# The last quarter of a key bank is loaded at loop step 19 instead of 16

**Profiler page.** One profiled execution on the slowest core, in us unless ns is written; L12 is line 12 of the kernel. 1 busy time (PEld: TensorE's weight loads), 2 busy tenths in 40 slices (PEclk: granted clock), 3 DMA queues, 4 the chain that ended last, 5 costly groups with the idle time before them and its releaser, 6 DMA issues.

```text
span 213.3 us, 5771 instructions
## 1 busy us (share of the span) xinstructions
PE 197.2 (92%) x2383; PEld 154.3 (72%) x2383; DVE 152.5 (71%) x271; ACT 151.1 (71%) x257; POOL 132.6 (62%) x106
## 2 busy tenths in 40 slices
PE   6889999999998998799999999999889899899973
PEld 6655557877876775587787968986468588899961
DVE  2689887766958486462978762778954888999853
ACT  2588788888979685564766699795454489859730
POOL 1139898799999999877772999009443217400650
PEclk9999999999999999999999999999979999999998
DMA  6993999999999999999978994398497600600001
GB/s 181 326 440 123 174 210 153 230 153 239 219 225 219 257 195 230 190 206 175 197 101 278 387 377 145 130 384 277 135 367 289 197 3 3 200 5 3 3 0 52
DMA packets 68602, 40.92 MB, mean 192 GB/s; under 512 B 54664, under 2 KB 64608, under 8 KB 68448
## 3 DMA queue, kind: packets, MB, share of 16 engines
q1 hardware_dynamic: 68576, 40.56, 75.4%
HBM read 26.66 MB, written 0.26 MB: 126 GB/s over the span
## 4 chain that ended last, share of the span: by engine, by line
PE 51%; DMA 13%; POOL 10%; DVE 9%; issue 8%; ACT 5%; SPq 2%; POOLq 0%; ACTq 0%
PE ps L610 16%; PE ps L645 12%; DMA region_t<-region 6%; PE ps L798 5%; DMA region_k<-in_L_ffn_w_dram 5%; POOL region_t L537 4%; PE ps L759 3%; PE ps L713 3%; DMA region_a<-in_L_xattn_Wq_dram 3%; POOL region_k L495 3%; PE ps L547 2%; POOL region_x L499 2%; DVE wo_sb L1138 2%; DVE region_a L1138 2%; DVE nmax L1303 2%
## 5 line engine op out<-in xcount | busy, mean ns | idle before, releaser
L1303 DVE TENSOR_REDUCE nmax<-ps 128x1 f32<-128x1024 f32 x32 | 39.0, 1220 | 20.1 <-PE ps L610 20.1
L645 PE MATMUL ps<-region_t,region_c 128*128 128x128 f16 x768 | 47.6, 219 | 3.2 <-DMA region_t<-region 1.7
L645 PEld LDWEIGHTS ps<-region_t,region_c 128*128 128x128 f16 x768 | 45.0, 98 | 7.0 <-DMA region_t<-region 3.1
L610 PE MATMUL ps<-region_x,region_q 128*128 128x512 f16 x192 | 46.5, 379 | 0.3 <-DVE region_q L1138 0.2
L465 POOL TENSOR_TENSOR region<-region_p,region 128x1024 f16<-128x1024 f32 x19 | 40.6, 2143 | 8.8 <-ACT region L962 8.6
L977 ACT ACTIVATE region_p<-ps,nbias 128x1024 f32<-128x1024 f32 x32 | 35.8, 1119 | 13.5 <-DVE nbias L1305 13.4
L610 PEld LDWEIGHTS ps<-region_x,region_q 128*128 128x128 f16 x192 | 17.3, 98 | 17.6 <-issue 1.3
L1140 DVE TENSOR_TENSOR region_t<-ps,region_t 128x512 f16<-128x512 f32 x34 | 22.1, 685 | 9.7 <-ACT region_t L923 4.9
L537 POOL TENSOR_TENSOR region_t<-region_t 128x272 f16<-128x272 f32 x12 | 12.9, 1093 | 22.0 <-ACT region_t L1106 20.6
L962 ACT CAST region<-region_p 128x1024 f16<-128x1024 f32 x18 | 18.8, 1046 | 5.7 <-DMA region_t<-region 4.0
L923 ACT CAST region_t<-ps 128x512 f16<-128x512 f32 x26 | 13.9, 586 | 6.3 <-PE ps L547 6.3
(11 more groups left out here) (210 smaller groups left out, 389.6 us busy)
## 6 DMA issues: line engine op xcount, KB each, us to landing
region<-in_L_ffn_w_dram SPq DMA_DIRECT2D x4, 1024.0 KB, 9.3
region_k<-in_L_ffn_w_dram SPq DMA_DIRECT2D x4, 1024.0 KB, 8.9
region_q<-in_L_ffn_w_dram SPq DMA_DIRECT2D x4, 1024.0 KB, 11.6
region_c<-in_L_ffn_w_dram SPq DMA_DIRECT2D x3, 1024.0 KB, 4.9
ctx_in<-in_ctx_dram SPq DMA_DIRECT2D x4, 512.0 KB, 5.4
region_k<-in_L_attn_v_dram SPq DMA_DIRECT2D x1, 2048.0 KB, 11.9
region<-in_L_attn_k_dram SPq DMA_DIRECT2D x4, 512.0 KB, 5.0
region_a<-in_L_xattn_Wq_dram SPq DMA_DIRECT2D x2, 512.0 KB, 5.5
```

Source lines behind the costliest of these rows:

```text
L610: mm = pe.matmul(score_ps(g)[:, half * BANK:(half + 1) * BANK], qt[:, qw, b, 2 * t:2 * t + 2, :], ctxT[:, b % 2, cw, half * BANK:(half + 1 ...
L645: mm = pe.matmul(bank(1, PV)[:, q * P:(q + 1) * P], ctx_sb[:, b, cw, c], pT[:, g % TURNED, pw, c, :], start=(c == 0 and cw + pw == 0), sto ...
L1303: dve.tensor_reduce(nmax[:, g:g + 1], score_ps(g), AX.X, ALU.max, negate=True).then_inc(nmax_ok, 1)
```

**Timings so far.**

- median of 3 runs: 215.37 us (213.56 to 216.42)
- profiled execution, its own time: 215.1 us
- its span: 213.3 us
- TensorE busy (matmul): 197.2 us, 92%
- VectorE busy: 152.5 us, 71%
- ScalarE busy: 151.1 us, 71%
- GpSimd busy: 132.6 us, 62%
- granted TensorE clock, mean: 0.988
- the dynamic DMA queue's packets: 75.4% of 16 engines' span
- transposes into region_t (tiles), 19 of them: median 4.9 us from issue to landing
- loads of the bank's keys, 4 of 512 KB: median 5.0 us from issue to landing

**Reference program.**

```python
h = layernorm(x)
q = (h @ Wq).heads(16);  k = (ctx @ Wk).heads(16);  v = (ctx @ Wv).heads(16)
x = x + (softmax(q @ k.T / 8) @ v) @ Wo + bo                  # cross-attention
s = layernorm(x) @ bank_k.T                                   # 256 tokens x 2048 keys
x = x + gelu(s / norm(s) * sqrt(2048)) @ bank_v               # bank
x = x + experts(layernorm(x))     # 8 experts, each takes its top 17 tokens of every batch
```

**Patch.** The load of piece 3 of the keys stands behind tile 19's transpose in SyncE's order, no longer behind tile 16's. The step at which the piece is split and transposed (24) is as before.

```diff
-        k_load_at = {5: 0, 8: 1, 11: 2, 16: 3}
+        k_load_at = {5: 0, 8: 1, 11: 2, 19: 3}
```

**Predicted.** TensorE was taken to set the pace in the attention loop, with the 16 DMA engines full too. The sum was 215.37 - 1.7 = 213.7 us; the prediction was 213.9 us, range 212.0 to 216.0.

**Effect.** The edit saved 0.9% of the run time.

The kernel with the load at step 19 takes 212.33 us (median of 20 runs, 211.87 to 214.06). The ratio is 0.991, with a 95% interval of 0.989 to 0.993: 1.8 us or 0.9% faster.

What follows compares the result with a forecast made beforehand.

Steps and rivals of the forecast that it cites:

- That wait as the gain: Attention loop, tile 17's product: TensorE's 1.73 us wait for its transpose goes, and the kernel gains 1.7 us.
- What the load cost: issue or bytes: SyncE's queue at tile 17's transpose: it goes in about 1.1 us sooner and no longer shares the engines with 512 KB.
- The landing at 84 us: Attention loop: tile 17's transpose, with the load three tiles later, was expected to land at about 84 us.
- No slack behind the wait: TensorE has nothing idle from the wait to the loop's end, so the gain carries to tile 26's transpose, issued at 106.78.
- What could be given back: Tile 20's transpose, behind the load, can spare a few microseconds of about 13; the keys arrive at 92 us, just in time.
- The strongest way to the other side: Load lands 3 us late, ScalarE and SyncE stand behind it, experts' weights come 3 us late; kernel takes about 216.7 us.

**Why the prediction was right.**

The main cause of the 1.8 us is that tile 17's transpose no longer lands late: the 512 KB of keys, which went through the DMA engines just ahead of it, had made TensorE stand still 1.73 us for it in a stretch with no later wait to absorb that.

**That wait as the gain.** The prediction named the one wait of TensorE for a transpose on the chain that ended last, 1.73 us (1.85 in a second trace), and took it as the sum: 1.7 us. Measured are 1.8 us (ratio 0.991, interval 0.989 to 0.993), and 1.91 us between two fixed points of the loop in the traces. With the load left out altogether the kernel gained 2.0 us (interval 0.982 to 0.997 of the time before), and in the loop as much as with the load at step 19: 35.69 and 35.68 us from tile 12's product to tile 26's transpose, against 37.59 before. The predicted range of 212.0 to 216.0 us would have held the kernel before (214.14 us) as well; it is the wait and the runs that bear the account out, and not the range.

**What the load cost: issue or bytes.** The prediction gave both, about 1.1 us of SyncE's time and the shared engines. The bytes are the larger part. With 8 KB left at step 16 and the rest moved, the transpose still went in at 79.4 us, and the kernel gained 1.6 us all the same. With all 512 KB issued 1.8 us ahead of the old moment by ScalarE, no load standing ahead of the two transposes there in SyncE's order, tile 16 was 0.8 us late for TensorE and the kernel gained only 0.9 us. The Trainium skill states the rule in "DMA: Bandwidth & Descriptors", section "Issuing engines are not separate DMA queues": loads started by any engine run on the same 16 DMA engines and interleave. The trace agrees: the transpose beside ScalarE's load flew 6.2 us, where it had flown 4.3. The two costs were not separated beyond this: 0.3 us for the issue alone and 0.8 us for the bytes from the other queue do not add up to the 1.9 us by which tile 17's product came later before the change.

**The backlog ahead, which the prediction left out.** It looked at the keys' load alone. With that load left at step 16 and the 1024 KB of Wo moved from step 14 to 19, SyncE's entries behind Wo's old place, up to tile 17's transpose, went in up to 3.4 us sooner and TensorE's wait was gone too, although tile 17's transpose stood directly behind the same 512 KB (5.89 us of flight). So the keys' load made the transpose late only on top of what was already queued. Either load could be taken away.

**The landing at 84 us.** Too early by 1 us. Tile 17's transpose flew 6.3 us in the kernel after and landed at 85.1, just as its product could start at 85.3. The time did not suffer, but the margin is 0.2 us in that trace and not the 1 us that the prediction had. With the same order of issues up to there it flew 4.9 us where the later load was left out and 4.8 us where the load went in one step later. Why it differs by 1.5 us is open.

**No slack behind the wait.** In the kernel before TensorE was busy for all 31.60 us from 88.4 to 120 us, and from 87 to 97 us for 10.00 of 10.00 us before and after. So its work moved forward as one block, and tile 26's transpose with it. The experts' weights behind it started at 111.65 instead of 112.72 us, in a loop that began 0.38 us later: 1.45 us sooner.

**What could be given back.** This step the prediction had wrong, though the time does not show it. It took the product of tile 20, 13 us after the issue, for what needs that tile's transpose first, and the keys' own arrival for what their cast waits for. The keys landed at 91.5 us, in time. But their cast had to wait for tile 20's transpose, which held its staging slot and flew 7.2 us behind the load: it came at 95.2 and not at 92 us, ScalarE stood 3.31 us, and GpSimd 3.26 us behind it. TensorE had work in hand for all of it, and GpSimd reached tile 26 with 0.30 us to spare. That this cost nothing was near to luck. In the kernel in which Wo's 1024 KB stood at that place, ScalarE waited 4.5 us, GpSimd had no pause left, and 0.9 us of the gain was lost before tile 26. The strongest way to the other side, work of ScalarE held up behind step 19, was thus a real one, but it goes through the staging slot, and at twice the bytes it cost 0.9 us and not 3.

**The level.** The forecast of 213.9 us was 1.6 us above the 212.33 measured. Of these, 1.2 us are the three runs that it started from (215.37 us, where 20 runs gave 214.14). The other 0.3 us are the gain: the forecast stood 1.5 us under its start (its sum of 1.7 us less 0.2 that it gives no reason for), and 1.8 us came.

**What to carry to other kernels.**

In a loop whose DMA engines are full, a load can cost its bytes to the transfers that come next, so put it ahead of the transfers that have the longest time until they are needed. Count every reader of these, also the next user of a buffer that the transfer holds: tile 20's product was 13 us away, but its staging slot was wanted 3.3 us before it was free. Look for the neighbours one by one: with the load one step later instead of three the kernel gained 0.9 us and not 1.8, as another transpose with little slack stood behind it. Moving the issue to another engine's queue did not take the bytes out of the way: the kernel gained 0.9 us so.

**What the runs showed of the hardware.**

- The flight of a transpose directly behind a 512 KB load in SyncE's order is no fixed price. Between 38 and 112 us of the eight traces it was 4.8 to 7.4 us; at the old place of the load it was 7.29 and 7.44 us, and 5.89 us with Wo's load out of the queue. Behind Wo's 1024 KB it was 7.5 to 9.6 us. Tile 17's with no load ahead flew 4.8, 4.9 and 6.3 us in three kernels. One place in the same kernel can differ as much: tile 14's transpose flew 5.68 us in one trace of the kernel before and 7.18 us in the other.
- SyncE's time for one issue differs in the same stretch: transposes took it 1.6 to 6.6 us each, the load of 8 KB 1.06 us, and the same 512 KB 0.57 us at step 19 where it had taken 1.00 at step 16.
- VectorE's copy at L1327 (128x256) took 0.90 us in the kernel after and 1.16 and 1.75 us in two others (the load split in two, and Wo's load moved), depending on when GpSimd's instruction beside it had started. It ended 0.15 us after that instruction in all eight traces; with nothing of GpSimd's beside it the next one took 0.29 us.
- The granted clock of TensorE is full in both kernels throughout the loop. It fell to half (0.50, 1.2 GHz) for 3.4 us at 157.0 us in the first trace of the kernel before and at 155.1 us in that of the kernel after. From 150 to 156 us TensorE was busy 5.12 and 4.56 of 6 us there; but in the second trace of the kernel before it was busy 5.11 us and the clock did not fall. Four of the eight traces have such a dip, and they take 106.3 to 106.6 us from tile 26's transpose to the end of the span, the four others 104.8 to 105.1. These about 1.5 us are nearly as much as the effect studied here, in a stage that the change doesn't touch, so two single traces are compared at a point ahead of it.
